# Slot list held on chip, plan and all shared tiles in the attention stage, up products ahead of the transposes

### What is the reference?

```python
scores = jax.nn.sigmoid(x @ gate_w.T) + bias
topk_w, topk_idx = jax.lax.top_k(scores, TOPK)          # TOPK = 4, E = 16
topk_w = topk_w / (jnp.sum(topk_w, axis=-1, keepdims=True) + 1e-20)
cw = jnp.sum(jax.nn.one_hot(topk_idx, E) * topk_w[..., None], axis=1)
g = jnp.einsum('th,eih->eti', x, Wg)
u = jnp.einsum('th,eih->eti', x, Wu)
zw = silu(g) * u * cw.T[:, :, None]
out = jnp.einsum('eti,ehi->th', zw, Wd)
out = out + silu(x @ Sg.T) * (x @ Su.T) @ Sd.T
# around it: x = x + layernorm(ffn(layernorm(x)))
```

### Which lines change?

In the attention stage: the four shared tiles are all done there; the plan is made there; the slot list is laid out so that slot s of the list stands in partition s % 128, is read once into SBUF when all is scattered, and the first expert's weights and rows are fetched. In the expert stage: the three reads of the slot list per tile become copies within SBUF by GpSimd (`pick`); per step the up products of tile v-1 stand ahead of the transposes of tile v; ScalarE and VectorE split a tile's up weights ahead of its rows; the final statistics are finished in two halves in place of eight blocks. `plan_tiles` is moved, with other buffer names. Buffer declarations are left out of the diff.

```diff
+                slots_of = slot8[:, i, 0:TOP1]
+                nc.vector.tensor_scalar(whole[:, 0, :], slots_of, 1.0 / P, -(P + 1) / (2.0 * P), ALU.mult, ALU.add).then_inc(s_whole, 1)
+                dve.wait_ge(s_whole, 4 * i + 1)
+                nc.vector.tensor_scalar(whole[:, 1, :], whole[:, 0, :], ROUND, None, ALU.add).then_inc(s_whole, 1)
+                dve.wait_ge(s_whole, 4 * i + 2)
+                nc.vector.tensor_scalar(whole[:, 2, :], whole[:, 1, :], -ROUND, None, ALU.add).then_inc(s_whole, 1)
+                nc.vector.tensor_scalar(whole[:, 3, :], slots_of, -1.0, float(ROW_STEP), ALU.add, ALU.mult).then_inc(s_whole, 1)
+                dve.wait_ge(s_whole, 4 * i + 4)
+                nc.vector.scalar_tensor_tensor(out=moe["slot"][:, TOP1 * i:TOP1 * (i + 1)], in0=whole[:, 2, :],
+                                               scalar=1.0 - SLOT_ROWS, in1=whole[:, 3, :], op0=ALU.mult,
+                                               op1=ALU.add).then_inc(s_slot, 1)
...
+            sp.wait_ge(s_pv, PACK0[-1])
+            sp.wait_ge(s_plan, 1)
+            apart(sp)
+            e = sp.value_load(tiles[0:1, 0:1], min_val=0, max_val=E1 - 1)
+            sp.dma_start(moe["raw_gu"][:], io["gu"][bass.ds(e, 1)].rearrange("a p k n -> p (a k) n")).then_inc(moe["s_rg"], 16)
+            sp.dma_start(moe["raw_dn"][:], io["dn"][bass.ds(e, 1)].rearrange("a p k n -> p (a k) n")).then_inc(moe["s_rd"], 16)
+            sp.wait_ge(moe["s_scattered"], 16 * TOP1 * NB)
+            lists = moe["lists"]
+            sp.dma_start(lists[:].rearrange("p n a -> p (n a)"), io["slots"].rearrange("(p n) a -> p (n a)", p=P)
+                         ).then_inc(moe["s_lists"], 16)
+            for q in range(2, N_SHARED):
+                e_store(q)
+            sp.wait_ge(s_eout, 16 * N_SHARED)
...
+            pool.wait_ge(s_plan, 1)
+            pool.wait_ge(moe["s_lists"], 16)
+            apart(pool)
+            at = pool.value_load(tiles[0:1, MAX_TILES:MAX_TILES + 1], min_val=0, max_val=ROW_STEP - 2)
+            nc.gpsimd.tensor_copy(moe["ids"][:], moe["lists"][:, bass.ds(at, 2), 0:1]).then_inc(moe["s_ids"], 1)
+            pool.wait_ge(moe["s_ids"], 1)
+            for c in range(2):
+                nc.gpsimd.indirect_dma_start(moe["xg"][:, c, :], None, io["rows"],
+                                             bass.IndirectOffsetOnAxis(ap=moe["ids"][:, c, :], axis=0)
+                                             ).then_inc(moe["s_xg"], 16)
...
+            plan_tiles()
+            for q in (2, 3):
+                e_gate(q)
+                e_z_low(q)
+            dve.wait_ge(s_plan, 1)
...
+            pe.wait_ge(s_counts, NB)
+            pe.wait_ge(s_copied, 2 * NB)
+            nc.tensor.matmul(plan_at[:, 0:MAX_TILES], moe["counts"][:, NB, :], ones[:, 0:MAX_TILES], start=True,
+                             stop=True).then_inc(s_cnt, 1)
+            e_rise(2)
+            pe.wait_ge(s_n, S // WIDE)
+            nc.tensor.matmul(plan_at[:, MAX_TILES:2 * MAX_TILES], tri16[:], n_t[-1][:], start=True, stop=True).then_inc(s_cum, 1)
+            pe.wait_ge(s_flags, 3)
+            nc.tensor.matmul(plan_at[0:1, 0:3 * MAX_TILES], ones[0:E1, 0:1], flags[:].rearrange("e a u -> e (a u)"), start=True,
+                             stop=True).then_inc(s_prow, 1)
+            e_rise(3)
+            e_fall(2)
+            e_fall(3)
...
-                    sp.dma_start(ids_out[n][:], slots_of(sp, w)).then_inc(s_ids_out[n], 16)
...
-                    sp.dma_start(share[par][:], slots_of(sp, v - 2)).then_inc(s_share[par], 16)
...
-                sp.dma_start(ids[par][:], slots_of(sp, v)).then_inc(s_ids[par], 16)
...
+                if exist[0] and not early(v, 1):
                     gather(v, par, rnd)
-                if exist[4] and not shared(v - 4):
+                if exist[2]:
+
+                    if not early(v, 4):
+                        pool.wait_ge(s_yc, 2 * v - 6)
+                        apart(pool)
+                    pick(share[par], 2, v - 2).then_inc(s_share[par], 1)
+                if exist[4]:
                     w, n, w_rnd = scattered(v, par, rnd)
-                    pool.wait_ge(s_ids_out[n], 16 * w_rnd + 16)
+                    if not (isinstance(w_rnd, int) and w_rnd == 0):
+                        pool.wait_ge(s_ys[n], 32 * w_rnd)
+                    apart(pool)
+                    pick(ids_out[n], 1, w).then_inc(s_ids_out[n], 1)
+                    pool.wait_ge(s_ids_out[n], w_rnd + 1)
                     pool.wait_ge(s_yc, 2 * w + 2)
                     apart(pool)
-                    if isinstance(w, int) and w == LEFT:
-                        pool.wait_ge(s_base_out, 16 * LEFT)
-                    elif n == 1 or not isinstance(w, int) or w > LEFT:
+                    if not early(w, 1):
                         pool.wait_ge(s_ys[1 - n], 32 * (w_rnd + n))
                         apart(pool)
                     for c in range(2):
                         nc.gpsimd.indirect_dma_start(
-                            io["ys"], bass.IndirectOffsetOnAxis(ap=ids_out[n][:, c, 1:2], axis=0), ysb[n][:, c, :], None,
+                            io["ys"], bass.IndirectOffsetOnAxis(ap=ids_out[n][:, c, :], axis=0), ysb[n][:, c, :], None,
                             bounds_check=S + WIDE - 1, oob_is_err=True, compute_op=ALU.add).then_inc(s_ys[n], 16)
...
+            def pick(dst, column, tile):
+
+                at = pool.value_load(table[0:1, bass.ds(tile + MAX_TILES, 1)], min_val=0, max_val=ROW_STEP - 2)
+                src = lists[:, bass.ds(at, 2), column:column + 1]
+                return nc.gpsimd.tensor_copy(dst[:], src.bitcast(F32) if column == 2 else src)
+
             def gather(v, par, rnd):
-                pool.wait_ge(s_ids[par], 16 * rnd + 16)
-                pool.wait_ge(s_xT, v - 1)
+                if not (isinstance(rnd, int) and rnd == 0):
+                    pool.wait_ge(s_xg[par], 32 * rnd)
+                    apart(pool)
+                pick(ids[par], 0, v).then_inc(s_ids[par], 1)
+                pool.wait_ge(s_ids[par], rnd + 1)
+                if not early(v, 2):
+                    pool.wait_ge(s_xT, v - 1)
                 apart(pool)
                 for c in range(2):
                     nc.gpsimd.indirect_dma_start(xg[par][:, c, :], None, io["rows"],
-                                                 bass.IndirectOffsetOnAxis(ap=ids[par][:, c, 0:1], axis=0)
+                                                 bass.IndirectOffsetOnAxis(ap=ids[par][:, c, :], axis=0)
                                                  ).then_inc(s_xg[par], 16)
...
-            for i in range(NB):
-                pool.wait_ge(s_mv, i + 1)
...
+            for n in range(2):
+                half = slice(n * NB // 2, (n + 1) * NB // 2)
+                pool.wait_ge(s_mv, (n + 1) * NB // 2)
+                nc.gpsimd.tensor_scalar(ve[:, half, :], mv[:, half, 1:2], EPS, 1.0, ALU.add, ALU.mult).then_inc(s_ve, 1)
+                pool.wait_ge(s_ve, n + 1)
+                nc.gpsimd.tensor_tensor(rstd[:, half, :], ve[:, half, :],
+                                        neg_half[:].unsqueeze(1).to_broadcast([P, NB // 2, 1]), ALU.pow).then_inc(s_rstd, 1)
+                pool.wait_ge(s_rstd, n + 1)
+                nc.gpsimd.tensor_tensor(ve[:, half, :], mv[:, half, 0:1], rstd[:, half, :], ALU.mult).then_inc(s_mr, 1)
+                pool.wait_ge(s_mr, n + 1)
+                nc.gpsimd.tensor_scalar(shift[:, half, :], ve[:, half, :], -1.0, 1.0, ALU.mult, ALU.mult).then_inc(s_shift, 1)
 
...
                 if new:
+                    if not early(v, 2):
+                        act.wait_ge(s_gu, v - 1)
+                    split_up(v, par, rnd)
                     act.wait_ge(s_xT, v + 1)
-                    if not (isinstance(v, int) and v < 2):
-                        act.wait_ge(s_gu, v - 1)
                     nc.scalar.copy(x_hi[par][:], psX[:]).then_inc(s_xhi, 1)
-                if new and not shared(v):
-                    split_up(*weight_set(v, par), rnd + par)
-                if mid and not shared(v - 1):
-                    act.wait_ge(s_y, 2 * v - 4)
-                    split_down(*weight_set(v - 1, 1 - par), rnd)
+                if mid:
+                    if not early(v, 3):
+                        act.wait_ge(s_y, 2 * v - 4)
+                    split_down(v - 1, 1 - par, rnd - 1 + par)
                 if mid:
                     act.wait_ge(s_gu, v)
...
                 if new:
+                    split_up(v, par)
                     dve.wait_ge(s_xhi, v + 1)
                     nc.vector.tensor_tensor(x_lo[par][:], psX[:], x_hi[par][:].bitcast(F32),
                                             ALU.subtract).then_inc(s_xlo, 1)
-                if new and not shared(v):
-                    split_up(*weight_set(v, par))
-                if mid and not shared(v - 1):
-                    split_down(*weight_set(v - 1, 1 - par))
+                if mid:
```

(108 more changed lines are left out.)

203 lines of the change are left out of this document (60 added, 143 removed).

### What did one profiled run look like?

One profiled execution on the slowest core, in us unless ns is written; L12 is line 12 of the kernel. 1 busy time (PEld: TensorE's weight loads), 2 busy tenths in 40 slices (PEclk: granted clock), 3 DMA queues, 4 the chain that ended last, 5 costly groups with the idle time before them and its releaser, 6 DMA issues. The chain is left out here.

```text
span 1279.5 us, 24199 instructions
## 1 busy us (share of the span) xinstructions
PE 1043.5 (82%) x8374; PEld 728.5 (57%) x8374; DVE 798.3 (62%) x1722; ACT 661.9 (52%) x1288; POOL 441.0 (34%) x730
## 2 busy tenths in 40 slices
PE   0877998889988998799998899887389888897870
PEld 0874554446645456454555445455288778787760
DVE  2667786767776677577778877614355455555433
ACT  2332774654565475455555556653256555555542
POOL 3322442422322123233323442222214454544444
PEclk9997998979999899898999889997598998999895
DMA  5254322111313111411242231011458888988855
GB/s 191 70 174 129 99 93 90 63 34 34 96 34 105 48 31 59 126 56 47 60 125 67 59 72 35 18 40 50 180 183 218 215 234 217 234 211 234 215 100 148
DMA packets 107378, 143.80 MB, mean 112 GB/s; under 512 B 24095, under 2 KB 71071, under 8 KB 103808
## 3 DMA queue, kind: packets, MB, share of 16 engines
q1 hardware_dynamic: 94608, 115.21, 28.9%
q0 software_dynamic: 12672, 27.32, 11.0%
HBM read 98.00 MB, written 44.29 MB: 111 GB/s over the span
## 5 line engine op out<-in xcount | busy, mean ns | idle before, releaser
L1137 DVE TENSOR_REDUCE b_mraw<-b_psU 128x1 f32<-128x512 f32 (+2 forms) x728 | 375.1, 550 | 144.2 <-PE b_psU L1395 96.6
L946 ACT ACTIVATE c_pt<-b_psE 128x512 f32<-128x512 f32 (+2 forms) x604 | 319.0, 557 | 278.8 <-PE b_psE L1420 276.4
L1392 PE MATMUL b_psU<-b_stack 96*128 96x512 bf16 (+2 forms) x728 | 243.1, 346 | 27.5 <-DMA b_stack<-k_stack_scratch 14.9
L1420 PE MATMUL b_psE<-b_stack 99*128 99x256 bf16 (+1 forms) x1208 | 220.9, 273 | 14.5 <-ACT c_pt L946 11.8
L1440 PE MATMUL b_psO<-c_pt,v 128*32 128x256 f32 (+3 forms) x2304 | 167.5, 405 | 6.0 <-ACT b_ob L961 3.0
L1420 PEld LDWEIGHTS b_psE<-b_stack 99*128 99x128 bf16 x1208 | 93.0, 102 | 102.9 <-ACT c_pt L946 58.2
L1392 PEld LDWEIGHTS b_psU<-b_stack 96*128 96x128 bf16 x728 | 71.6, 100 | 120.7 <-DVE b_mraw L1137 60.6
L2028 PE MATMUL m_psG<-m_x_hi,m_gu_hi 128*128 128x256 f32 x448 | 134.0, 299 | 0.6 <-DVE m_z L1974 0.6
L2028 PE MATMUL m_psG<-m_x_lo,m_gu_hi 128*128 128x256 f32 x448 | 130.7, 292 | 0.0
L2028 PE MATMUL m_psG<-m_x_hi,m_gu_lo 128*128 128x256 f32 x448 | 130.2, 291 | 0.0
L851 POOL TENSOR_SCALAR_AFFINE_SELECT c_pt<-c_pt 128x1024 f32<-128x1024 f32 (+1 forms) x80 | 73.6, 919 | 125.7 <-ACT c_pt L946 125.6
(11 more groups left out here) (292 smaller groups left out, 1988.8 us busy)
## 6 DMA issues: line engine op xcount, KB each, us to landing
m_raw_gu<-in_gu SPq DMA_DIRECT2D x27, 1024.0 KB, 6.7
m_raw_dn<-in_dn SPq DMA_DIRECT2D x27, 512.0 KB, 4.7
b_stack<-q_stack_scratch SPq DMA_DIRECT2D x64, 192.0 KB, 2.8
q_stack_scratch<-a_piece SPq DMA_DIRECT2D x48, 128.0 KB, 2.0
q_stack_scratch<-c_piece SPq DMA_DIRECT2D x48, 128.0 KB, 2.0
ctx_scratch<-b_ob SPq DMA_DIRECT2D x16, 256.0 KB, 2.5
c_ctx_raw<-ctx_scratch SPq DMA_DIRECT2D x64, 64.0 KB
ctx_scratch<-b_ob SPq DMA_DIRECT2D x32, 128.0 KB, 1.8
```

Of the source, the lines that this page charges most:

```text
L946: nc.scalar.activation(pt[at % P_BUFS][:, j, 0:width], psE[E_BANK[E_AT["score", k]]][:, 0:width], ACT.Exp, scale=SCALES[X // (KINDS * NKV) ...
L1137: nc.vector.tensor_reduce(raw, psU[U_BANK[u]][:, 0:nk], AX.X, ALU.max).then_inc(s_max, 1)
L1392: last = nc.tensor.matmul(out[:, 0:nk], stack[0:STACK, slot, q0:q0 + P], stack[0:STACK, slot, k_at:k_at + nk], start=True, stop=not diagonal)
L1420: last = nc.tensor.matmul(psE[E_BANK[E_AT["score", k]]][:, col:col + to - q0], stack[rows, slot, k_at:k_at + P], stack[rows, slot, q_at:q_ ...
```

### How long did it take before?

| what | value |
|---|---|
| median time | 1279.64 us |
| the profiled execution's own time, and its span | 1281.27 us, 1279.5 us |
| TensorE, VectorE, ScalarE, GpSimd busy | 82%, 62%, 52%, 34% of the span |
| last slot indices of the routing made at | 896.6 us |
| transposes of the first shared tile here, of the first expert tile start at | 916.8, 952.6 us |
| transposes of the last tile start at | 1220.3 us |
| last scatter of results issued, landed | 1248.9, 1256.0 us |
| one gate product (VectorE L1974), one SiLU (ScalarE L1874) | 687 ns, 600 ns |
| granted clock, 880 to 920, 980 to 1220 us | 0.50 to 0.54, 0.91 to 0.96 |
| busy share of the DMA engines, 980 to 1220 us | 0.82 to 0.92 |

### What happened to the run time?

Run time went down by 1.3%.

The changed kernel takes 1262.76 us (median of four, 1261.29 to 1270.08); the kernel before took 1281.05 us beside it. The ratio is 0.987 with a 95% interval of 0.983 to 0.991. The profiled execution took 1261.88 us, its span is 1260.2 us.

The account below looks back on a forecast made before the run. Bound: the wait chain between up products over one accumulator, about 11.1 us a step, not TensorE (9.4). 929 + 25 x 11.1 + 5.5 = 1212; 17 more, 1229; tail 20, 1249; 2 for DMA queues: 1251 us, 1228 to 1272 eight times in ten.

Parts of the forecast that it names:

- the chain over the slot read and the gather: Expert stage before: waits from transposes through splits, sync queue, slot-list read and gather set 11.6 us a step; slot reads 3 to 4.
- a chain of its own, over one up accumulator: Expert stage, new order: next up products wait for this tile's gate product; a step becomes about 11.1 us.
- the way between up products: Expert stage: transposes 1.1, high part 1.0, low part 1.2, down-weight parts 1.3, gate product 0.7, hand-offs 0.2: 5.5 us.
- the DMA queues' crowding: Whole kernel: 2 us added to the sum of 1249 for crowded DMA queues.
- the sum: Whole kernel: 1229 us up to the last scatter's landing plus a tail of about 20, 1249 us before the added 2.
- the first term that was mis-sized: Start of expert stage: first up products near 929 us, then 25 steps of 11.1 plus 5.5, the last ending near 1212.
- the second mis-sized term: After the last up products: down products, evacuation and the last scatter, 5.3 us to land, add 17: 1229 against 1256 before.
- the tail: End of kernel: 23.5 us falls to about 20 by the halved statistics.
- The strongest way to a slower end: GpSimd's queue: three more copies per tile, gathers behind serial scatters; at 12.6 us a step, end near 1288; slower overall 0.06.

### Why was the prediction right, and where it was short?

The kernel went from 1281.05 to 1262.76 us (ratio 0.987). The main cause is that the slot list is held on chip: with its old layout and the three reads per tile from DRAM put back and everything else as changed, the kernel took 1290.3 us, 1.011 of before (1.006 to 1.016). The layout is not the reason: with the reads put back in the new layout and transposes first the kernel took 1.013 of before, against 0.974 with the list on chip. The new order of the loop works against it: with the list on chip and transposes put back ahead of the up products, it took 1245.2 us, 0.974 (0.970 to 0.978). Four kernels, all with the shared tiles, the plan and the statistics as changed and the up weights split first:

| ratio to before | list on chip | three reads a tile, old layout |
|---|---|---|
| up products first | 0.987 | 1.011 |
| transposes first | 0.974 | 1.005 |

Point by point, against the forecast of 1251 us (1228 to 1272):

- That the chain over the slot read and the gather set the old step, and that taking the reads off would free it: right. GpSimd's gathers waited 99.8 us for slot reads between 960 and 1220 us before, and TensorE 36.9 us for gathers; after the change neither wait is there.
- That the new order makes a chain of its own, over one up accumulator, and that this gives a step of about 11.1 us where TensorE alone would allow 9.4: right. Measured 11.07 us, all of TensorE's waits being for the gate product (33.2 us in 23 waits). The terms were 5.5 us for the way between up products, measured 1101.74 - 1096.61 = 5.13, and 5.7 for the up products, measured 5.94. They miss in opposite directions, so that 11.1 met 11.07 as closely as this was in part luck. The runs show it as a cause, not only in the trace: with the down-weight split, 1.28 us in this chain, moved behind the gate product, the step fell to 9.82 us and the kernel to 1231.0 us, 0.965 of before.
- That the DMA queues' crowding would add 2 us: not shown. The DMA engines were busy 0.89 to 0.94 of the time in the loop (980 to 1180 us), yet with half of the up weights' bytes left out the share fell to 0.80 to 0.84 and the time stayed at 1262.6 us. The Trainium skill, Perfetto Trace Analysis, section Identifying the Most-Contended Engine, says to judge DMA by memory bandwidth rather than by occupancy, which 16 engines make misleading. By that rule the share of 0.94 does not by itself show a limit, and the trace agrees: 246 GB/s went with it, and with the down-weight split moved the same stretch carried 274. By luck the 2 us stood in for something else: the sum was one of the trace's span, and the kernel's time is 1.7 us longer than its span (1261.88 against 1260.2).
- That the first expert tile's up products would start at 929 us and then go in steps of 11.1: the first term that was mis-sized. They started at 933.0 us; at 928.6 TensorE only began that tile's transposes, after 9.7 us idle. The first two steps took 12.3 and 12.6 us: their up products needed 7.2 and 7.4 us, at a granted clock of 0.80 and 0.77 in the mean, in place of 5.94 at 1.00. The last up products ended at 1218.3 us in place of 1212.
- That 17 us lie between the last up products and the landing of the last scatter: the second mis-sized term, measured 21.7. The kernel before has the same 21.7 (1234.3 to 1256.0 us), so 4.7 us of the forecast gain were never there to win. I took one scatter behind the last products; there are three in a row, each held until the one before has landed. In the changed kernel their second halves are issued 7.84 us apart:

```profile
1219.17 5.17 DMA ys_scratch<-m_ysb,m_ids_out
...
1227.01 5.17 DMA ys_scratch<-m_ysb,m_ids_out
...
1234.85 5.18 DMA ys_scratch<-m_ysb,m_ids_out
```

- That the tail falls from 23.5 to 20 us by the halved statistics: right, 23.4 to 20.1, and 23.4 again with the statistics put back by block.
- Together: 4.0 us at the start, 2.4 in the steps, 4.7 in the scatters and 1.7 between span and time make 12.8 us more than the sum; the 2 us that had been added take some of it back, and the median lies 0.9 above the profiled execution. So the kernel came out 11.8 us above the forecast.
- The strongest way to a slower end, scatters holding up GpSimd's queue at 12.6 us a step: it did not come with the list on chip. The kernel with the old list and its reads put back, which makes none of the three copies, runs into it, with 11.4 to 14.1 us a step from 1101 us on.

The earlier start by itself is worth little: with only the shared tiles, the plan and the statistics changed and the loop as before, the kernel took 1274.9 us, 0.997 of before (0.994 to 1.000). Nor are the 7.6 us by which the up products start earlier in the changed kernel the early plan's alone: in that kernel with the loop as before they start 3.0 us earlier, and with the list on chip and transposes first 3.0 us later than before, because in both the first up products wait for the second tile's rows (TensorE waits 7.0 and 9.2 us for that gather). No run separates what the early plan, the early fetch and the new order each give to the start.

Left open are three things. The first is why the accumulating scatters land later when the slot reads run beside them, though the DMA engines are less busy (0.77 to 0.80 between 1100 and 1180 us). With the old list in the changed kernel the second half of a scatter landed 6.0 to 10.6 us after its issue (980 to 1180 us), with transposes first and the list on chip 5.7 to 9.3, in the changed kernel 4.8 to 6.1. The second is how much of the old wait was the read itself and how much its place in the sync queue. In the chain of before, that queue first issued the next down weights (L1785) and then two other slot reads, so that 4.5 us passed before the read that the gather needed (L1776), which took 3.6 us to land:

```profile
1039.63 0.33 SPq L1785
...
1044.08 0.03 SPq L1776
...
1044.14 3.60 DMA m_ids<-slots_scratch
```

No run kept the reads and moved them ahead of the weights or to another queue. The third is what a second up accumulator would give. The Trainium skill, Perfetto Trace Analysis, section Optimizing Tensor Performance, says that independent groups of matmuls should rotate through PSUM banks so that reading one out overlaps the next group's products; no run here tried it.

### What carries over to other kernels?

When a transfer is taken off a loop's chain, write down the chain that comes next before putting the work in a new order: here transposes, row split, down-weight split and gate product between two uses of one accumulator together with the up products themselves added up to a step of 11.1 us that was then measured at 11.07, and moving the one piece of work on it that nothing near needs (the down-weight split) further down the same queues was worth about 28 us (0.987 to 0.965 of before). Small reads that decide where the next transfer goes can be worth bringing on chip in one piece: here it was 2.4% of the kernel (1.011 to 0.987). At the end of a pipeline count every serial transfer still in it, not only the last.

### What did the runs show of the hardware?

TensorE's granted clock stayed at 1.00 (2.4 GHz) from 980 to 1220 us in the changed kernel, though it idled 1.4 us in each step; before, with waits of up to 5.4 us, it averaged 0.93 between 960 and 1220 us. In nine of the 26 expert tiles the 48 up products took 6.4 to 7.8 us before, at a granted clock of 0.71 to 0.88, in place of 5.7 to 5.9 at 1.00: some 12 us together. From the third tile on the changed kernel has none of these. How much of the loop's gain this is, no run separates.

The two kernels with the slot reads put back and the up products first ran at two speeds within one execution: the changed kernel with the old list did 13 steps at 11.05 us and the rest at 11.4 to 14.1. Its scatters had landed 11.9 us apart in the mean from the start, so they may have fallen behind until the two result buffers were full; no run tests this. Its executions spread from 1280 to 1295 us.
